# Moving zero fills and side work inside the sort stage of a graph layer with a routed feed-forward layer

### What is the reference?

```python
def reference(x, src, dst, edge_weight, gnn_W, gnn_bias, gate_w, w1, w3, w2, sw1, sw3, sw2):
    # x: 2048 x 512; 32768 edges (src, dst, weight), all float32
    HW = layernorm(x) @ gnn_W
    msgs = edge_weight[:, None] * HW[dst]
    agg = segment_sum(msgs, src, num_segments=2048)
    x = x + relu(agg + gnn_bias)

    xf = layernorm(x)
    scores = sigmoid(xf @ gate_w.T)                  # 64 experts
    top_scores, top_idx = top_k(scores, 2)
    top_scores = 2.5 * top_scores / (top_scores.sum(-1, keepdims=True) + 1e-20)
    # each token goes to its two experts (at most 1024 tokens each)
    # y_e = (silu(x_e @ w1[e]) * (x_e @ w3[e])) @ w2[e], hidden size 256
    routed = weighted_sum_of_the_two(y, top_scores)
    shared = (silu(xf @ sw1) * (xf @ sw3)) @ sw2
    return x + shared + routed
```

### What was edited?

SyncE no longer waits for the last product ahead of the four zero fills of `ys_dram`, and fill q is issued after scatter group 2q+1 in place of 2q+6 (a group is 8 of the 120 scatters, 15 groups). In each tile of the sort stage, the split of a part of the shared weights comes behind the four column pairs on ScalarE and on VectorE, where it came ahead of them; and the store of a product tile is issued in the next tile, ahead of that one's pairs, where it came at once behind the copy out of PSUM.

```diff
--- before.py
+++ after.py
@@ -308,9 +308,8 @@
             sp.dma_start(sort_dram.rearrange("(p a n) f -> p a (n f)", p=P, n=D // 8),
                          zero_row.unsqueeze(1).to_broadcast([P, CHUNKS * 8 // D, D // 2])).then_inc(table_zeroed, 16)
             zero_part = 16
-            sp.wait_ge(hw_ready, TILES)
             for q in range(2 * YROWS // P // zero_part):
-                sp.wait_ge(scatter_issued, 2 * q + 6)
+                sp.wait_ge(scatter_issued, 2 * q + 1)
                 sp.dma_start(ys_dram.rearrange("(p r) (h n) -> p (r h) n", p=P, h=2)[:, zero_part * q:zero_part * (q + 1)],
                              zero_row.unsqueeze(1).to_broadcast([P, zero_part, D // 2])).then_inc(ys_zeroed, 16)
 
@@ -709,31 +708,37 @@
                                                     scale=sort_rec[:, f, bass.ds(first + c, 1)])
                 last.then_inc(sort_act, 1)
 
-            def product(b, s, ahead=True):
+            def hw_store(b, s):
+
+                act.wait_ge(hw_evac, b + (s + 3))
+                act.dma_start(hw_dram[bass.ds(b * P + s * P, P), :], hwb[:, s % 2]).then_inc(hw_stored[s % 2], 16)
+
+            def product(b, s, ahead=True, before=True):
 
                 if ahead:
                     x_copy(b, s + 1)
-                part = bass.ds(sw_part * b + sw_part * s, sw_part)
-                nc.scalar.copy(sw_hi_flat[:, part], sw_raw_flat[:, part]).then_inc(sw_hi_done, 1)
+                if before:
+                    hw_store(b, s - 1)
                 for j in range(PAIRS_EACH):
                     n = PAIRS_EACH * s + j
                     fields(PAIRS_EACH * b + n, j % 2, 2 * PAIRS_EACH * b + 2 * n)
+                part = bass.ds(sw_part * b + sw_part * s, sw_part)
+                nc.scalar.copy(sw_hi_flat[:, part], sw_raw_flat[:, part]).then_inc(sw_hi_done, 1)
                 act.wait_ge(hw_ready, b + (s + 1))
                 if within(b, 1):
                     act.wait_ge(hw_stored[s], 8 * b)
                 nc.scalar.copy(hwb[:, s], psum[:, 6 + s]).then_inc(hw_evac, 1)
-                act.wait_ge(hw_evac, b + (s + 3))
-                act.dma_start(hw_dram[bass.ds(b * P + s * P, P), :], hwb[:, s]).then_inc(hw_stored[s], 16)
 
             act.wait_ge(w_split, 1)
             x_copy(0, 0)
-            product(0, 0)
+            product(0, 0, before=False)
             product(0, 1)
             with act.Fori(1, TILES // 2 - 1) as i:
                 product(2 * i, 0)
                 product(2 * i, 1)
             product(TILES - 2, 0)
             product(TILES - 2, 1, ahead=False)
+            hw_store(TILES - 2, 1)
             for n in range(PAIRS_EACH * TILES, SORT_PAIRS):
                 fields(n, n % 2, 2 * n)
             act.wait_ge(turned, 2)
@@ -968,12 +973,12 @@
 
                 if ahead:
                     normalise(b, s + 2)
+                for j in range(PAIRS_EACH):
+                    n = PAIRS_EACH * s + j
+                    pair(PAIRS_EACH * b + n, j % 2, 2 * PAIRS_EACH * b + 2 * n)
                 part = bass.ds(sw_part * b + sw_part * s, sw_part)
                 v.wait_ge(sw_hi_done, b + (s + 1))
                 v.tensor_tensor(sw_lo_flat[:, part], sw_raw_flat[:, part], sw_hi_flat[:, part].bitcast(fp32), ALU.subtract)
-                for j in range(PAIRS_EACH):
-                    n = PAIRS_EACH * s + j
-                    pair(PAIRS_EACH * b + n, j % 2, 2 * PAIRS_EACH * b + 2 * n)
 
             v.wait_ge(w_hi_done, 3)
             v.tensor_tensor(bias_lo[:], bias_f, bias_hi[:].bitcast(fp32), ALU.subtract)
```

### What did one profiled run look like?

The page is one execution under the profiler, slowest core; times in us unless marked ns, Lnnn a source line. Parts: engine busy times, 40 slices in busy tenths (PEclk is TensorE's granted clock), DMA queues, the critical chain, the costliest instruction groups (busy, mean ns, idle before and its releaser), DMA issues. The chain is left out here.

```text
span 1158.4 us, 18488 instructions
## 1 busy us (share of the span) xinstructions
PE 934.4 (81%) x3628; PEld 633.6 (55%) x3630; DVE 837.3 (72%) x1740; ACT 541.5 (47%) x937; POOL 616.4 (53%) x534
## 2 busy tenths in 40 slices
PE   3088888557899899999999983699999998999750
PEld 0054444323566566666556662477777776777640
DVE  7977777536676667776677739788888878888736
ACT  0066667412333323333333212088777777778630
POOL 1477776257765646666666300155555555554630
PEclk7599999768999999999999986599999999999985
DMA  8001000866665645555555402379888988999739
GB/s 326 1 21 29 29 29 29 285 179 182 195 193 157 174 142 154 163 164 167 168 170 173 118 9 91 115 288 331 318 324 317 332 316 320 325 322 331 281 111 373
DMA packets 83657, 224.43 MB, mean 194 GB/s; under 512 B 18384, under 2 KB 27472, under 8 KB 83123
## 3 DMA queue, kind: packets, MB, share of 16 engines
q1 hardware_dynamic: 44466, 131.61, 31.8%
q0 software_dynamic: 34560, 84.20, 24.8%
q10 hardware_dynamic: 4608, 8.39, 2.0%
HBM read 202.38 MB, written 38.52 MB: 208 GB/s over the span
## 5 line engine op out<-in xcount | busy, mean ns | idle before, releaser
L431 POOL DMA_INDIRECT raw<-hw_dram,scan x256 | 266.6, 1041 | 177.4 <-SPq L331 77.5
L752 ACT ACTIVATE gw_hi<-raw,scan x158 | 111.9, 721 | 284.8 <-PE psum L598 213.0
L266 PE MATMUL psum<-sw_hi,xt_hi 128*128 128x512 f32 x448 | 187.2, 418 | 2.1 <-DVE acc L1044 2.1
L267 PE MATMUL psum<-sw_hi,xt_lo 128*128 128x512 f32 x448 | 179.9, 402 | 0.0
L268 PE MATMUL psum<-sw_lo,xt_hi 128*128 128x512 f32 x448 | 179.5, 401 | 0.0
L437 POOL DMA_INDIRECT scratch<-xn_dram,rec x62 | 108.4, 1748 | 112.7 <-DVEq L1179 84.3
L412 POOL DMA_INDIRECT sort_dram<-rec,work x120 | 127.4, 1061 | 74.6 <-issue 39.3
L601 PE MATMUL psum<-raw,row_w 128*128 x316 | 163.9, 601 | 0.0
L1020 DVE SCALAR_TENSOR_TENSOR gw_lo<-raw,scan,gw_hi x158 | 118.5, 750 | 59.2 <-ACT gw_hi L752 45.5
L441 POOL DMA_INDIRECT ys_dram<-scratch,rec x58 | 87.1, 1502 | 125.1 <-ACT scratch L815 116.9
L597 PE MATMUL psum<-gw_hi,row_oh 128*128 x158 | 100.5, 636 | 29.4 <-DVE gw_lo L1020 29.2
(11 more groups left out here) (250 smaller groups left out, 1769.7 us busy)
## 6 DMA issues: line engine op xcount, KB each, us to landing
scan<-in_L_ffn_w_dram SPq DMA_DIRECT2D x96, 512.0 KB, 5.5
work<-in_L_ffn_w_dram SPq DMA_DIRECT2D x96, 512.0 KB, 5.6
ys_dram<-zeros SPq DMA_DIRECT2D x4, 2048.0 KB, 16.2
acc<-in_x_dram SPq DMA_DIRECT2D x1, 4096.0 KB, 15.0
hw_dram<-scratch ACTq DMA_DIRECT2D x16, 256.0 KB, 3.3
raw<-hw_dram,scan POOLq DMA_INDIRECT x256, 3.7
xn_dram<-scratch ACTq DMA_DIRECT2D x16, 256.0 KB, 3.1
raw<-ys_dram SPq DMA_DIRECT2D x8, 512.0 KB, 8.0
```

The lines of the kernel that those rows point to most:

```text
L266: pe.matmul(o, a_hi, b_hi, start=first, stop=False)
L267: pe.matmul(o, a_lo, b_hi, start=False, stop=False)
L431: pool.indirect_dma_start(ring[:, PAIR * j + r], None, hw_dram, bass.IndirectOffsetOnAxis(sdst[:, t:t + 1], 0)).then_inc(gathered[j], 16)
L752: nc.scalar.activation(g_hi[:, bass.ds(((q + b) % 2) * 2 + s, 1), :], ring[:, bass.ds((q % QUADS_RING) * QUAD + 2 * s, 1), :], ACT.Copy, s ...
```

### How long did it take before?

| what | value |
|---|---|
| time, median of 3 runs | 1156.21 us (1152.93 to 1158.37) |
| the profiled execution | 1160.21 us, span 1158.4 us |
| TensorE (PE) busy | 934.4 us, 81% |
| VectorE (DVE) busy | 837.3 us, 72% |
| GpSimd (POOL) busy | 616.4 us, 53% |
| ScalarE (ACT) busy | 541.5 us, 47% |

### Did it help?

The kernel now needs 1.0% less time.

The changed kernel takes 1146.58 us (median of 12 runs, 1140.44 to 1149.13), the kernel before 1157.83 us in the same comparison (12 runs, 1151.48 to 1162.18). The ratio is 0.9899, 95% interval [0.9872, 0.9925]: about 11 us, 1.0%, faster.

What follows compares the result with a forecast made beforehand. The sort stage was taken as bound by one-hot building and matmuls, then at its end by a transfer. Gains of 12.9 + 1.5 + 1, about 15 us, gave 1141 us, range 1133 to 1147.

Steps and rivals of the forecast that it cites:

- main term: At the sort's end, the scattered table's load no longer queues behind the zero fills: 12.9 us less waiting before the merge.
- the clock: Behind the sort's end, a shorter idle stretch should give back perhaps 1 to 2 us through TensorE's granted clock.
- the reordered pairs: In the sort loop, moving the split behind the column pairs was given 0 to 4 us, likeliest 1.
- the load's own time: At the sort's end, the scattered table's load was taken to need 5.75 us once issued soon after the last scatter.
- forecast landing near 215 us: At the sort's end, the scattered table would arrive near 215 us, ahead of TensorE's last column pair.
- VectorE's 34.2 us of waits for the split: In 16 sort tiles, most of these waits would go, but they are not TensorE's own path.
- The fills beside the scatters: During the scatters, fills of about 6 us each share DMA engines; some delay fits in 8 us of slack.
- The way to a slower kernel: Each fill stops the scatters over 6 us, the last ending past 231 us: about 1163 us; slower by over 0.5% 0.02.

### Why was the prediction right in its main term and too high in two others?

The forecast was 1141 us, 15 us below the 1156.21 us of before: 12.9 us from the table's wait, 1.5 us from the clock and 1 us from the reordered pairs. The measured gain is 11.25 us between the medians, and 1146.58 us is only just inside the forecast range of 1133 to 1147. The main term came out; the two others gave nothing in the measured time.

**The main cause of the outcome: the load of the scattered table no longer waits behind 8 MB of zero fills on the same queue.** The forecast said that the merge (VectorE's addition of the loaded table to the PSUM sums), which started at 236.32 us after 14.36 us of waiting for that load, would start near 223.5 us, when the last column pair is done. With the fills alone moved it started at 223.40 us, 12.92 us earlier, and the kernel took 1145.76 us against 1158.19 (ratio 0.9892 [0.9863, 0.9922]); the full change has 0.9899 [0.9872, 0.9925]. With the table's load put ahead of the fills and the fills left where they were, so that they ran on at 347 GB/s beside the last pairs, the ratio was 0.9880 [0.9843, 0.9917]. So it was the place in the queue, and not the traffic that the fills make. The times from issue to landing show it too (count, KB each, median us), first before, then after:

```profile
ys_dram<-zeros SPq DMA_DIRECT2D x4, 2048.0 KB, 16.2
work<-sort_dram SPq DMA_DIRECT2D x1, 512.0 KB, 12.9
...
ys_dram<-zeros SPq DMA_DIRECT2D x4, 2048.0 KB, 10.8
work<-sort_dram SPq DMA_DIRECT2D x1, 512.0 KB, 3.4
```

The forecast took 5.75 us for the load's own time. That is how long SyncE was held in issuing it behind the fills; the load itself landed 12.9 us after its issue there and 3.4 us after it on a free queue. The forecast landing near 215 us lies between the measured ones by luck: 213.3 us with the fills alone moved, and 220.9 us with the full change, whose last scatters come later.

The Trainium skill, DMA: Bandwidth & Descriptors, section "Two DMAs through the same engine are not ordered", says that descriptors within one queue of one DMA engine start in order. The trace agrees: the load of 0.5 MB that lands in 3.4 us on a free queue took 12.9 us behind the fills, and landed at 236.2 us, after the last of them at 234.9.

**The reordered pairs: forecast 1 us gained; the loop gained about half of that, two losses that the forecast did not have took more, and in time nothing was gained.** The forecast saw rightly that VectorE's 34.2 us of waits for the split were not TensorE's path. They fell to 13.6 us, but VectorE's waits for TensorE to free a one-hot buffer rose from 7.8 to 28.7 us: 42.0 us of waiting before, 42.3 us after. The pairs were ready sooner and waited longer. The loop became only 0.04 us a tile quicker: from the second product to the thirteenth, eleven tiles, it took 105.51 us after (69.78 to 175.29) and 105.97 before (69.63 to 175.60), and 105.91 to 105.98 in the three other kernels without the reorder. With the reorder alone the whole kernel's ratio was 1.0003 [0.9982, 1.0024].

What the reorder cost in the trace, against the run with the fills alone: the merge came at 225.28 us in place of 223.40. Of these 1.88 us, 1.33 had arisen by the last product (205.15 against 203.82 us). At the thirteenth product the full change was still 0.23 us ahead (175.29 against 175.52); the next two tiles took 20.87 us in place of 19.31. In them one product took 4.57 us in place of 3.60, and the granted clock was 0.86 (start us, us, engine, line, operation; in the last line the window, its us, busy us of PE, PEld, DVE, ACT and POOL, the clock, DMA share, GB/s):

```profile
175.29 3.60 PE L529 MATMUL psum<-raw,hid 128*128 128x512 f32 x8
185.60 4.57 PE L529 MATMUL psum<-raw,hid 128*128 128x512 f32 x8
...
184.00:196.00 12.00, 10.48 (x32) 6.36 (x33) 7.28 (x19) 7.26 (x22) 9.35 (x9) 0.86 0.08 23
```

The trace with the reorder alone has one such dip too (a product of 4.50 us at 89.22 us, granted clock 0.85 from 88 to 98 us); the traces without the reorder have none in this part of the loop. Why the clock dips there was not tried. The other 0.55 us lie behind the last product. There the last scatter starts at 213.1 us in place of 206.2, GpSimd's iota behind it at 214.04 in place of 207.34, and TensorE's low clock comes later as well: from 219 to 222 us it was granted 0.50 in place of 1.00, and the last pair's four matmuls took 2.05 us in place of 1.16. Which of these makes the 0.55 us was not tried. The scatters' lateness belongs to the reorder: GpSimd spends 135.2 us on them with the full change and 136.5 with the reorder alone, against 127.4 before and 127.6 with the fills alone; single ones take up to 1.98 us with it, and none over 1.33 us without. The gain survives since the table, issued at 217.53 us and landed some 3.4 us later, is still ahead of the last pair's end at 225.24 us.

**The clock: forecast 1 to 2 us given back by a shorter idle stretch; none was.** TensorE did get more clock, but where it did it was not the limit. From the merge to the first gather it was granted 0.50 before and 1.00 after, and that took 2.85 and 2.86 us. From the first gather to the first block sum it was granted 0.75 before and 0.82 after, and that took no less time (the window, its us, busy us of PE, PEld, DVE, ACT and POOL, the clock, DMA share, GB/s; before, then after):

```profile
239.17:266.29 27.12, 16.42 (x35) 7.33 (x34) 9.79 (x24) 8.20 (x12) 20.91 (x21) 0.75 0.66 187
...
228.14:255.88 27.74, 15.11 (x34) 6.59 (x34) 9.79 (x24) 8.07 (x12) 21.53 (x21) 0.82 0.65 183
```

The first blocks run at the pace of the gathers, which start 1.26 us apart in both kernels; from the first gather to the first matmul of the aggregation it takes 7.52 us before and 7.55 us after. From the merge to the last block sum it is 427.3 us before, 429.5 us after and with the fills alone, and 428.3 us without fills; where these 1 to 2 us come from is not shown. A term was credited for an engine that was not the limit of that stage.

**The fills beside the scatters: forecast that some delay would fit in the slack; there was none to fit.** With the fills alone moved the last scatter started at 206.2 us against 206.3, and products and merge came within 0.1 us of those of a kernel without any fills. In time the kernel without fills was 3.75 us quicker (1142.01 against 1145.76 us, ratios 0.9857 [0.9828, 0.9887] and 0.9892 [0.9863, 0.9922]); whether early fills cost something behind the merge stays open. The way to a slower kernel that the forecast named, fills that stop the scatters, did not happen.

So the sum of the merge reads 12.92 us for the queue less 1.88 us for the reorder: 11.04 us. Behind it the profiled execution with the full change lost 2.2 us up to the last block sum (663.6 to 654.8 us, 8.8 us earlier) and was 9.1 us quicker in the feed-forward stage. That last figure is not shown to be the change's: in six profiled executions, each of another kernel, the time from the last block sum to the end was between 485.1 and 497.1 us. It was 497.1 us with the fills alone moved, whose profiled execution was the slowest of its six (1151.76 us), and 485.1 us with the table's load put first. With such a spread two profiled spans can lie 17.9 us apart while the medians differ by 11.

### What carries over to other kernels?

When a small load that everything waits for is issued on the queue of a large transfer that nobody needs yet, the queue's order is the cost: issue the load first, or the large transfer much earlier. Here the wait was gone either way, and with the load first even while the fills ran at 347 GB/s. Before crediting the removal of an engine's waits, ask what the engine will wait for next: here VectorE's waits changed their releaser and kept their sum. Ask the same of a higher clock: here it came in a stretch that the gathers paced, and gave nothing back.

### What did the runs show of the hardware that was not expected?

- 8 MB of zero fills in 1 KB pieces did not slow the issue of the small indirect scatters beside them. From 43 to 113 us, where the early fills run and the DMA engines move 141 GB/s in place of 21, GpSimd spends 54.15 us on scatters with the fills alone moved, and 54.16 us both before and without any fills. When the scatters' data lands these three traces do not show.
- VectorE's one-hots are stretched beside GpSimd's iota and cast. The two that make a pair's tile one-hots take 0.61 us together, and at most 2.09 to 2.16 us beside them, in every one of the six traces and whether or not fills are running. With the fills alone moved, where no fill runs any more at that time:

```profile
204.92 0.63 DVE L958 TENSOR_SCALAR gw_lo<-iota_f,slot_tile 128x256 fp32r<-128x256 f32 x2
...
206.41 2.08 DVE L958 TENSOR_SCALAR gw_lo<-iota_f,slot_tile 128x256 fp32r<-128x256 f32 x2
207.34 1.00 POOL L417 IOTA work<- 128x1024 int32 x1
208.40 1.58 POOL L418 CAST onehot<-work 128x1024 f32<-128x1024 int32 x1
```

  The Trainium skill, SBUF — State Buffer, section "SBUF: two separate sides", says that VectorE and GpSimd share a pair of ports that is an exclusive lock: of a VectorE operation that needs it (one in a two-port mode, or one with two SBUF inputs beside a GpSimd operation that reads SBUF) and a GpSimd operation, the one that starts first holds it for its whole instruction and the other blocks. The trace agrees in that the two one-hots end at 208.49 us, just behind the iota at 208.34. But at 0.61 us they would have ended at 207.02, before the iota's record starts at 207.34; what held them first, and whether these one-hots run in such a mode, no run here shows.
- Moving work of VectorE and ScalarE in time slowed GpSimd's scatters: single ones take 1.95 to 1.98 us in the two kernels with the reorder, 1.33 us at most in the four without. Which of the moved pieces does it was not tried.
